# Reshaping how the routing block builds its slot marks, reordering the weight loads, and dropping one mid-loop GpSimd drain

## What was changed

In `build_route`, the slot mark (plane 2) is made as the difference of two comparisons with the slots' edges, in place of an integer shift, a copy and an equality; plane 0 moves from DVE to GpSimd; GpSimd's constants change with it. SP issues the expert weights ahead of the recurrence's nine small loads. In `build_experts`, the drain that GpSimd executed in the second layer at slot 31 of 39 is gone.

```diff
--- before.py
+++ after.py
@@ -872,15 +872,16 @@
         place = sb("place", [P, E, NT])
         cum = sb("cum", [P, 1 + E * NT])
         count, tiles, end, off = (sb(n, [P, E]) for n in ("count", "tiles", "end", "off"))
-        over, slot, column = sb("over", [P, E], I32), sb("slot", [P, NT], I32), sb("column", [P, NT], I32)
-        columnb, columns = sb("columnb", [P, NT], BF16), sb("columns", [P, SLOTS], BF16)
+        over, slot = sb("over", [P, E], I32), sb("slot", [P, NT], I32)
         slotno = sb("slotno", [1, SLOTS])
         ended, past = sb("ended", [1, SLOTS, E]), sb("past", [1, SLOTS])
         slotf, lane = sb("slotf", [P, NT]), sb("lane", [P, NT], BF16)
+        edge = sb("edge", [P, SLOTS + 1])
+        reached = sb("reached", [P, NT, SLOTS + 1], BF16)
         intile = sb("intile", [P, NT, 3, SLOTS], BF16)
         lanes = sb("lanes", [P, P], BF16)
         atlane = sb("atlane", [P, NT, P], BF16)
-        part = sb("part", [P, 1])
+        tileno, part = sb("tileno", [P, NT], BF16), sb("part", [P, 1])
         found, back, low = sb("found", [P, 3, SLOTS]), sb("back", [P, SLOTS]), sb("low", [P, SLOTS])
         spare = sb("spare", [P, SLOTS])
         r_in, w_in, stat_s, scale_s, xn_s, tr_s, xT_s, logit_s = (sem(n) for n in (
@@ -900,11 +901,11 @@
                 sp.dma_start(xn_dram[LNT * P * q:LNT * P * (q + 1), P + 1:].rearrange("(t p) d -> p t d", p=P),
                              X[:, LNT * q:LNT * q + LNT, :]).then_inc(x_out, 16)
             if weights:
-                mixing.load(sp)
                 w1, w2, w1s, w2s = weights
                 for e in range(E):
                     sp.dma_start(w1s[:, e, :, :].rearrange("p a n -> p (a n)"), w1[e]).then_inc(w_in, 16)
                     sp.dma_start(w2s[:, e, :, :], w2[e].rearrange("(k p) n -> p k n", p=P)).then_inc(w_in, 16)
+                mixing.load(sp)
             sp.wait_ge(pmax_s, 1)
             for q in range(LN):
                 sp.dma_start(xn_dram[LNT * P * q:LNT * P * (q + 1), 0:P + 1].rearrange("(t p) d -> p t d", p=P),
@@ -927,7 +928,7 @@
                            allow_small_or_imprecise_dtypes=True).then_inc(const_s, 1)
             ch.link(nc.gpsimd.iota(slotno[:], [[P, SLOTS]], base=0, channel_multiplier=0,
                                    allow_small_or_imprecise_dtypes=True))
-            for dst, step, base, mul in ((columns, 1, 0, 0), (lanes, 1, 0, 0), (part, 1, 0, 1),
+            for dst, step, base, mul in ((edge, P, 0, 0), (lanes, 1, 0, 0), (tileno, 1, 0, 0), (part, 1, 0, 1),
                                          (spare, P, NT * P, 1)):
                 nc.gpsimd.iota(dst[:], [[step, dst.shape[-1]]], base=base, channel_multiplier=mul,
                                allow_small_or_imprecise_dtypes=True).then_inc(const_s, 1)
@@ -935,6 +936,9 @@
                 norm_scale(nc, pool, ch, mv, rstd, half, q, stat_s, scale_s)
             if spent:
                 nc.clear_and_free_semaphores(spent)
+            pool.wait_ge(tile_s, 1)
+            nc.gpsimd.tensor_tensor(intile[:, :, 0, :], intile[:, :, 2, :], tileno[:].unsqueeze(2).broadcast_to([P, NT, SLOTS]),
+                                    ALU.mult).then_inc(lane_s, 1)
 
         @block.scalar
         def _(act):
@@ -946,7 +950,7 @@
             act.wait_ge(shift_s, 1)
             nc.scalar.activation(ex[:], ex[:], ACT.Exp).then_inc(exp_s, 1)
             act.wait_ge(tile_s, 1)
-            act.wait_ge(const_s, 8)
+            act.wait_ge(const_s, 9)
             nc.scalar.activation(intile[:, :, 1, :], intile[:, :, 2, :], ACT.Copy, scale=part[:]).then_inc(lane_s, 1)
 
         @block.tensor
@@ -988,7 +992,7 @@
             normalise_tokens(nc, dve, ch, X, xn, stats, mv, rstd, stat_s, scale_s, xn_s)
             dve.wait_ge(logit_s, B)
             dve.wait_ge(r_in, 32)
-            dve.wait_ge(const_s, 8)
+            dve.wait_ge(const_s, 9)
             wide = [P, NT, E]
             ch.link(V.tensor_tensor(logit[:], logit_ps[:], rb[:].unsqueeze(1).broadcast_to(wide), ALU.add))
             ch.link(V.tensor_reduce(best[:], logit[:], AX.X, ALU.max))
@@ -1022,17 +1026,13 @@
             ch.link(V.tensor_tensor(place[:], place[:], hotb[:], ALU.mult))
             ch.link(V.tensor_reduce(slotf[:], place[:].rearrange("p e t -> p t e"), AX.X, ALU.add))
 
-            marks = [P, NT, SLOTS]
+            edges = [P, NT, SLOTS + 1]
             ch.link(V.tensor_copy(slot[:], slotf[:]))
-            ch.link(V.tensor_scalar(column[:], slot[:], 7, None, ALU.arith_shift_right))
-            ch.link(V.tensor_copy(columnb[:], column[:]))
-            V.tensor_tensor(intile[:, :, 2, :], columnb[:].unsqueeze(2).broadcast_to(marks),
-                            columns[:].unsqueeze(1).broadcast_to(marks), ALU.is_equal).then_inc(tile_s, 1)
             ch.link(V.tensor_scalar(slot[:], slot[:], P - 1, None, ALU.bitwise_and))
-            ch.link(V.tensor_copy(lane[:], slot[:]))
-            dve.wait_ge(tile_s, 1)
-            V.tensor_tensor(intile[:, :, 0, :], intile[:, :, 2, :], columns[:, 0:NT].unsqueeze(2).broadcast_to(marks),
-                            ALU.mult).then_inc(lane_s, 1)
+            V.tensor_copy(lane[:], slot[:])
+            ch.link(V.tensor_tensor(reached[:], slotf[:].unsqueeze(2).broadcast_to(edges),
+                                    edge[:].unsqueeze(1).broadcast_to(edges), ALU.is_ge))
+            V.tensor_tensor(intile[:, :, 2, :], reached[:, :, 0:SLOTS], reached[:, :, 1:], ALU.subtract).then_inc(tile_s, 1)
             for lo in range(0, NT, HALVES):
                 V.tensor_tensor(atlane[:, lo:lo + HALVES, :], lanes[:].unsqueeze(1).broadcast_to([P, HALVES, P]),
                                 lane[:, lo:lo + HALVES].unsqueeze(2).broadcast_to([P, HALVES, P]), ALU.is_equal)\
@@ -1104,8 +1104,6 @@
             for s in range(SLOTS):
                 if s + AHEAD < SLOTS:
                     load(s + AHEAD)
-                if s == SLOTS - R and not rwkv:
-                    nc.gpsimd.drain()
                 pool.wait_ge(yo_s, s + 1)
                 pool.sem_inc(pool_go, 1)
                 nc.gpsimd.indirect_dma_start(
```

## The program it belongs to

```python
def _L0_ffn_ref(hidden_states, router_w, router_b, w1, w2):
    x = hidden_states.reshape(-1, d)
    logits = x @ router_w + router_b
    route = jax.nn.softmax(logits, axis=1)
    max_prob = jnp.max(route, axis=1, keepdims=True)
    max_ind = jnp.argmax(route, axis=1)
    out = jnp.zeros_like(x)
    for e in range(num_experts):                 # 8 experts
        h = x @ w1[e]
        a, g = jnp.split(h, 2, axis=1)           # 512 wide each
        y = jax.nn.silu(a) * g @ w2[e]
        out = jnp.where((max_ind == e)[:, None], y, out)
    return (out * max_prob).reshape(b, s, d)
...
    x = L0_attn_a_x
    x = x + _L0_attn_a_ref(_layernorm(x, axis=-1), ...)
    x = x + _L0_ffn_ref(_layernorm(x, axis=-1), ...)
    x = x + _L0_attn_b_ref(_layernorm(x, axis=-1), ...)
    x = x + _L0_ffn_ref(_layernorm(x, axis=-1), ...)
```

## Baseline

| what | before |
|---|---|
| device time, median of 3 runs | 858.89 us (857.07 to 863.11) |
| the profiled execution's own time | 858.89 us |
| its span in the profile | 856.9 us |
| PE busy / DVE / ACT / POOL | 710.3 / 481.6 / 417.1 / 393.9 us |
| first route block (window of the trace) | 406.7 to 453.4 us |
| second route block | 674.7 to 721.5 us |

### One profiled run, no edit

How to read it: one execution, slowest core, us unless ns; L and a number is a source line. 1 busy time by engine, 2 the same in 40 slices (tenths; PEclk the granted TensorE clock), 3 DMA queues, 4 the chain that set the end, 5 groups by cost and what they waited for, 6 DMA issues and landing times. The chain is left out here.

```text
span 856.9 us, 23507 instructions
## 1 busy us (share of the span) xinstructions
PE 710.3 (83%) x9087; PEld 498.1 (58%) x9087; DVE 481.6 (56%) x1109; ACT 417.1 (49%) x595; POOL 393.9 (46%) x638
## 2 busy tenths in 40 slices
PE   5776999999998989997737999993997472999996
PEld 3332545454545445545726999992443372999995
DVE  6863455555555544523775555552899556455553
ACT  6344577767777767783113333332765111333331
POOL 6566142424242424250404666654686302566644
PEclk9897899999999999999557999996999655999999
DMA  5667443535344433000992222213000416222221
GB/s 163 154 178 179 94 135 78 154 74 134 85 115 119 123 88 74 6 4 3 213 285 56 65 66 64 66 48 107 1 0 1 83 18 118 55 64 65 65 52 24
DMA packets 67243, 74.49 MB, mean 87 GB/s; under 512 B 10812, under 2 KB 59582, under 8 KB 65025
## 3 DMA queue, kind: packets, MB, share of 16 engines
q1 hardware_dynamic: 60896, 58.07, 28.3%
q0 software_dynamic: 6240, 14.93, 6.5%
HBM read 40.63 MB, written 32.80 MB: 86 GB/s over the span
## 5 line engine op out<-in xcount | busy, mean ns | idle before, releaser
L520 ACT ACTIVATE prob<-scores 128x768 f32<-128x768 f32 (+1 forms) x192 | 165.1, 882 | 78.1 <-PE scores L647 76.9
L459 POOL TENSOR_SCALAR_AFFINE_SELECT prob<-prob 128x256 f32<-128x256 f32 x256 | 101.1, 410 | 202.3 <-ACT prob L520 200.6
L1206 PE MATMUL ffn_banks<-ffn_xTs,ffn_w1c 128*128 128x128 f32 x1248 | 156.8, 280 | 1.4 <-DVE ffn_xTs L1175 1.4
L1206 PEld LDWEIGHTS ffn_banks<-ffn_xTs,ffn_w1c 128*128 128x128 f32 x1248 | 149.9, 196 | 1.9 <-issue 1.9
L695 PE MATMUL acc<-prob,vpad 128*32 128x64 f32 (+4 forms) x3072 | 131.0, 300 | 9.6 <-issue 9.6
L1146 ACT ACTIVATE ffn_sa<-ffn_banks 128x512 f32<-128x512 f32 x78 | 46.6, 597 | 159.1 <-PE ffn_banks L1206 159.1
L618 DVE TENSOR_REDUCE mx<-scores 128x8 f32<-128x1024 f32 x64 | 78.4, 1224 | 75.3 <-PE scores L676 75.3
L1098 POOL DMA_INDIRECT ffn_xt<-ffn_xn_dram,tokens x78 | 76.4, 979 | 88.2 <-POOLq L853 32.6
L1217 PE MATMUL ffn_banks<-w2s,ffn_hgT 128*128 x624 | 89.9, 287 | 4.3 <-DVE ffn_hgT L1186 2.0
L1217 PEld LDWEIGHTS ffn_banks<-w2s,ffn_hgT 128*128 128x128 f32 x624 | 75.6, 191 | 22.0 <-issue 22.0
L524 ACT ACTIVATE prob<-scores 128x1024 f32<-128x1024 f32 x64 | 65.1, 1024 | 30.7 <-PE scores L661 29.0
(11 more groups left out here) (211 smaller groups left out, 1093.0 us busy)
## 6 DMA issues: line engine op xcount, KB each, us to landing
parts_dram<-parts SPq DMA_DIRECT2D x40, 256.0 KB, 2.9
ks<-parts_dram SPq DMA_DIRECT2D x16, 384.0 KB, 4.6
qs<-parts_dram SPq DMA_DIRECT2D x14, 384.0 KB, 4.5
k2s<-parts_dram SPq DMA_DIRECT2D x14, 384.0 KB, 4.6
parts_dram<-parts SPq DMA_DIRECT2D x40, 128.0 KB, 2.9
ffn_xn_dram<-xn SPq DMA_DIRECT2D x8, 516.0 KB, 9.8
ffn_xn_dram<-X SPq DMA_DIRECT2D x8, 512.0 KB, 9.7
w1s<-in_L_ffn_w_dram SPq DMA_DIRECT2D x8, 512.0 KB, 8.0
```

The lines of the kernel that those rows point to most:

```text
L459: sel = nc.gpsimd.affine_select(out=m, in_=m, compare_op=ALU.is_ge, fill=0.0, base=0, pattern=[[0, 2], [1, P]], channel_multiplier=-1)
L520: nc.scalar.activation(prob[:, n % RP, a, :].rearrange("p (h n) -> p h n", h=2)[:, :, 0:w], sc[:, slot:slot + 2, 0:w], ACT.Square, bias=1. ...
L1206: mm = nc.tensor.matmul(up[:, s % 2, a, P * k:P * k + P], w1c[:, s % 2, a, P * k:P * k + P], xT[:, s % R, :], start=True, stop=True)
```

## Timing with the edit

Change in run time: +0.87%.

| what | before | after |
|---|---|---|
| device time, median of 11 runs | 858.89 us (854.79 to 863.11) | 865.83 us (863.11 to 868.09) |
| ratio to before | | 1.0087, 95% interval 1.0068 to 1.0105, so +7.5 us (5.8 to 9.0) |
| the profiled execution's own time | 858.89 us | 866.77 us |
| its span in the profile | 856.9 us | 864.8 us |
| PE / DVE / ACT / POOL busy | 710.3 / 481.6 / 417.1 / 393.9 us | 712.8 / 484.6 / 417.1 / 402.8 us |

The account below looks back on a forecast made before the run. It took PE to bound the expert blocks, and GpSimd's drain to decide the program's end. Terms: -1.3 (PE's wait) - 0.4 (marks) + 6.5 (end drain) = +4.8 us on 858.9, giving 863.7 us, range 858.5 to 866.5.

Parts of the forecast that it names:

- The drain costs by the count of indirect DMAs, and without the one in the loop the cost moves to the open end: +6.5 us.: Program's end, behind the last scatter: the drain faces 78 indirect DMAs instead of 10, at about 0.10 us each; +6.5 us.
- PE gets back the 1.3 us that it waited for a late gather.: Last expert block: removing the slot 31 drain ends PE's 1.23 us wait for a gather at 840.80; about -1.3 us.
- The marks save 0.2 us per route block, since the product is hidden on GpSimd.: Route blocks: DVE roughly 0.4 us shorter to the marks, GpSimd's product an estimated 2.9 us; 0.2 us gained per block.
- The marks' change counts in both route blocks.: Both route blocks: the 0.2 us gain from the new marks was counted in each, 0.4 us in all.
- The reordered loads cost nothing.: Loads of weights and recurrence: they move the same bytes and land before they are needed; no change in time.
- The rival told beside the forecast: Program's end: drain costs fixed time or works off backlog during last slots, only gains remain; 857.2 us, no own chance given.
- the drain's net: Last expert block and program's end: +6.5 us for the longer end against -1.3 us for PE's wait.

## Looking back

### Why the prediction was right, and which terms it mis-sized

The main cause of the slowdown is the drain that was taken out of the loop of the last expert block. A drain of GpSimd costs time by the number of indirect DMAs that it issued since the last one, about 0.08 us each: the last drain of the program took 0.87 us with 10 of them, 3.32 us with 40 and 6.43 us with 78. Every block ends with one, and with the drain in the loop gone the one at the end of the program has 78 to account for in place of 10. From the start of the last scatter to the end, the program took 4.1 us before and 9.7 us after; with only that drain removed the end was 9.6 us; with the drain moved from slot 31 to slot 16, which leaves 40, it was 6.5 us. The changed kernel with only the drain put back was 1.0005 (0.9973 to 1.0037) of the time before, the changed kernel itself 1.0087 (1.0068 to 1.0105).

The forecast was 863.7 us, slower by 4.8 us; measured were 865.83 us and, by the ratio, 7.5 us (5.8 to 9.0). Point by point:

- *The drain costs by the count of indirect DMAs, and without the one in the loop the cost moves to the open end: +6.5 us.* Right in mechanism, and near in size: the end grew by 5.6 us. The forecast took 0.096 us each from the whole gap of 6.55 us; but 0.77 us of such a gap is GpSimd's ordinary idle time between two slots. It also took 0.10 us each from the 8.04 us of idle time behind the first expert block, of which the drain held GpSimd for only 6.5 us. The differences between ends give 0.082 us, and 68 of those are 5.6 us.
- *PE gets back the 1.3 us that it waited for a late gather.* Right: the 39 slots took 128.7 and 127.9 us in the two profiles with no drain in the loop, and 129.7 to 130.6 us in the five with it at slot 31, a gain of 1.8 us between the means. The drain's net is thus 5.6 - 1.8 = 3.8 us by the traces. The timed runs give 3.3 us (0 to 6.5) for its removal alone, and 7.0 us for the difference between the changed kernel with and without it, with about 3 us of uncertainty.
- *The marks save 0.2 us per route block, since the product is hidden on GpSimd.* This is the term that failed. The product was priced at 2.9 us and DVE was taken to run on undisturbed beside it. The price was not the fault. DVE's two comparisons of lanes and GpSimd's product ran one after the other: the first comparison took 2.28 us as ever, the product, issued 0.16 us behind it, ended 2.14 us after it, and the second comparison, 4.37 us where it takes 2.28 us alone, ended 2.14 us after the product. So the product's 4.26 us are half waiting, its own time is an estimated 2.1 us, and DVE, rid of 1.46 us of work, waited 2.1 us. The chain to the tokens became 1.1 us longer. With the product put back on DVE both comparisons took 2.28 us again and the chain was 0.5 us above the old one; those 0.5 us are the wide comparison (1.49 us) and subtraction (0.84 us), against the old equality (1.46 us) and two steps of 0.18 us. The Trainium skill, "SBUF — State Buffer", section "SBUF: two separate sides", says that a GpSimd operation that reads SBUF and a VectorE operation with two SBUF inputs need one shared port pair, that whichever starts first has it for its whole instruction, and that the other fully blocks. The trace agrees: the first comparison was not slowed at all, and the second ended 2.14 us after the product, about the 2.28 us that it takes alone. No run here times the product by itself.
- *The marks' change counts in both route blocks.* Only in part. In the first block the wait for the store of the normalised rows ended 0.8 to 2.8 us behind DVE's last operation in every profile but that of the kernel before, so a longer chain on DVE costs little there; the second block became 1.07 us longer, in all three profiles with the product on GpSimd. The timed runs of the marks alone gave 1.7 us (-0.9 to 4.4).
- *The reordered loads cost nothing.* Neither confirmed nor refuted: the order by itself timed at 0.9996 (0.9965 to 1.0027). In the trace of that kernel it does delay the store of the normalised rows by 3.3 us: SyncE issued it only after the nine small loads behind the weights, the first of which took 2.12 us to issue. The block's length in three profiles of the new order is 50.5 to 51.5 us and in five of the old 47.8 to 50.7. About 1.5 us may be its part.

By the traces the sum is then 3.8 us for the drain, 1.1 us for the marks and perhaps 1.5 us for the loads: 6.4 us of the 7.5 (5.8 to 9.0). How the rest divides stays open. That the total came so near is in part luck: the drain's net was forecast at 5.2 us, 1.4 too much, and the marks at -0.4 us, 1.5 too little. The rival told beside the forecast, a drain at a fixed price or one that works off its backlog while the last slots compute, would have left the end at 4.1 us. It fell with the drain removed alone, where the end was 9.6 us, and with the drain at slot 16, where the gap in the loop shrank to 4.30 us and the end grew to 6.5 us.

### What to carry to other kernels

A wait in the middle of a loop may be paying, ahead of time and in the shade of other engines, for something that would else be paid at the end, where nothing hides it: before you remove it, look at how long the same engine takes at the end of a block that has no such wait. Put a GpSimd drain where the work ahead of it has slack (at slot 16 the slots ran as fast as with no drain), and late, since what it leaves behind is paid in the open. Of the two, lateness weighed more here: the 39 slots and the end together took 133.8 to 134.7 us in the five profiles with the drain at slot 31, 135.4 with it at slot 16, and 137.5 and 138.4 without it. An idle gap ended by a transfer may vary from run to run of the same code; one pair of traces doesn't show that a change made it, and an operation moved to GpSimd is priced with what runs beside it on VectorE: here the two took turns, and the move cost VectorE more than it saved.

The same drain stands at the end of the first expert block, with 78 indirect DMAs and no drain in its loop. In the kernel before it ended at 673.2 us, 2.9 us behind ScalarE's last operation of the block. Whether a drain in the middle of that loop would win some of this back, no run here tried.

### What the runs showed of the hardware

- GpSimd's drain after indirect DMAs of 128 rows each costs about 0.08 us for each DMA issued since the last drain: 0.87 us for 10, 3.32 us for 40, 6.43 us for 78. It costs this even where they landed long before: behind the first expert block, with the recurrence's GpSimd work in between, the drain for 78 ended 6.5 us after GpSimd's last operation. All had 128 rows, so no run tells whether the DMAs count or their rows.
- GpSimd's product (128x1248 bf16) and VectorE's comparisons with two SBUF inputs (128x2048 bf16, 2.28 us each) did not overlap: issued 0.16 us behind the first comparison, the product ended 2.14 us after it, and the second comparison 2.14 us after the product.
- VectorE's subtraction of two bf16 operands read at a step of one, 128x1248, took 0.84 us; the equality and the product of the same size with a broadcast operand took 1.46 us. The Trainium skill, "VectorE: DVE Perf Modes", section "What auto-detection actually checks", tells of a mode that an operation takes when every tensor is 16-bit with a step of one or minus one; by that rule the subtraction runs in it and the broadcast ones don't, and the times agree.
